# A three-layer graph network: a quad's dense units ahead of its sums on TensorE

## The diff under test

In the loop over the quads of a dense layer TensorE issues the quad's dense units first, then the quad's sums and the placing of the group before. The other engines' programs are the same.

```diff
                 for q in range(DENSE_QUADS):
                     g, a = QUAD[QUAD_AT[layer] + q]
+                    for u in units_at(q):
+                        dense_unit(layer, u)
                     sum_quad(QUAD_AT[layer] + q)
                     if a == 0 and q > 0:
                         place_group(g - 1)
-                    for u in units_at(q):
-                        dense_unit(layer, u)
```

## The program it belongs to

```python
def _gcn_conv(x, W, b, src, dst, norm, n_nodes):
    xw = x @ W
    msg = xw[src] * norm[:, None]          # norm = dinv[src] * dinv[dst]
    out = jax.ops.segment_sum(msg, dst, num_segments=n_nodes)
    return out + b
...
h = _gcn_conv(x, W1, b1, ...); h = _gcn_conv(h, W2, b2, ...); h = _gcn_conv(h, W3, b3, ...)
return _layernorm(x + h)
```

## Baseline

| | |
|---|---|
| time, median of 3 | 3112.7 us (3108.02 to 3112.72) |
| profiled execution, its own time | 3116.94 us |
| its span | 3115.1 us |
| TensorE matmul busy | 2235.5 us (72%) |
| VectorE busy | 1280.7 us (41%) |
| ScalarE busy | 485.0 us (16%) |
| GpSimd busy (issue of gathers) | 1861.6 us (60%) |
| mean granted clock of TensorE | 0.845 |

### Its profile

The page is one execution under the profiler, slowest core; times in us unless marked ns, Lnnn a source line. Parts: engine busy times, 40 slices in busy tenths (PEclk is TensorE's granted clock), DMA queues, the critical chain, the costliest instruction groups (busy, mean ns, idle before and its releaser), DMA issues. The chain is left out here.

```text
span 3115.1 us, 31014 instructions
## 1 busy us (share of the span) xinstructions
PE 2235.5 (72%) x10243; PEld 769.7 (25%) x10368; DVE 1280.7 (41%) x3261; ACT 485.0 (16%) x903; POOL 1861.6 (60%) x1958
## 2 busy tenths in 40 slices
PE   7535656656666656678887878887678778787875
PEld 6201211111121211222222222322222222232221
DVE  8213334333333333333333333334444445444466
ACT  1401212111121222101111111111111111111111
POOL 0366666666666666346666666665366666666662
PEclk9767777777887877889988989998799889898987
DMA  6666777677767677557777777777577777777784
GB/s 229 221 182 190 214 207 214 210 226 222 214 211 217 209 215 214 164 174 229 231 223 231 226 229 231 231 226 239 174 233 240 235 227 239 239 238 237 233 253 153
DMA packets 266284, 679.74 MB, mean 218 GB/s; under 512 B 45715, under 2 KB 89680, under 8 KB 264336
## 3 DMA queue, kind: packets, MB, share of 16 engines
q0 software_dynamic: 153840, 503.26, 54.8%
q1 hardware_dynamic: 112288, 174.52, 16.4%
HBM read 603.33 MB, written 74.28 MB: 218 GB/s over the span
## 5 line engine op out<-in xcount | busy, mean ns | idle before, releaser
L757 POOL DMA_INDIRECT ring<-y_dram,kept x1914 | 1837.5, 960 | 1114.3 <-issue 544.3
L968 PE MATMUL ps<-ring,onehot 128*32 128x512 f32 x3828 | 590.0, 664 | 27.4 <-issue 13.2
L1748 DVE SCALAR_TENSOR_TENSOR acc<-ps,acc 128x512 f32<-128x512 f32 x364 | 250.8, 689 | 557.3 <-remote 261.3
L1563 DVE TENSOR_TENSOR onehot<-ps,kept 128x128 f32<-128x128 f32 x483 | 137.7, 287 | 645.9 <-remote 460.5
L1058 PE MATMUL ps<-ring,onehot 128*128 128x512 bf16 x1262 | 335.8, 409 | 81.3 <-DVE acc L1748 44.1
L979 PE MATMUL ps<-onehot 128*128 128x512 f32 x324 | 203.0, 711 | 130.8 <-issue 107.5
L1003 PE MATMUL ps<-w,w_sb 128*128 128x512 f32 x376 | 214.2, 722 | 72.3 <-issue 54.9
L1058 PE MATMUL ps<-ring,w 128*128 128x512 bf16 x851 | 221.6, 403 | 52.9 <-DVE acc L1748 25.4
L1589 DVE SCALAR_TENSOR_TENSOR acc<-ps,mask,acc 128x512 f32 x324 | 228.3, 746 | 69.6 <-issue 66.6
L1229 ACT COPY onehot<-ps 128x512 f32<-128x512 f32 x162 | 94.8, 585 | 841.8 <-PE ps L968 407.5
L1058 PEld LDWEIGHTS ps<-ring,onehot 128*128 128x128 bf16 x1299 | 129.5, 103 | 293.4 <-issue 171.2
(11 more groups left out here) (251 smaller groups left out, 1571.4 us busy)
## 6 DMA issues: line engine op xcount, KB each, us to landing
ring<-y_dram,kept POOLq DMA_INDIRECT x1914, 4.1
y_dram<-acc SPq DMA_DIRECT2D x99, 256.0 KB
bias<-y_dram SPq DMA_DIRECT2D x96, 256.0 KB
a_dram<-ring SPq DMA_DIRECT2D x14, 1568.0 KB
onehot<-a_dram SPq DMA_DIRECT2D x168, 128.0 KB
w<-a_dram SPq DMA_DIRECT2D x112, 128.0 KB
acc<-in_x_dram SPq DMA_DIRECT2D x1, 12288.0 KB
y_dram<-acc SPq DMA_DIRECT2D x12, 1024.0 KB
```

What stands on the lines that cost most here:

```text
L757: pool.indirect_dma_start(ring[:, s, :], None, y_dram[layer], bass.IndirectOffsetOnAxis(ap=rows, axis=0)).then_inc(done, 16)
L968: mm = pe.matmul(ps[k * WIDE:(k + 1) * WIDE, g % BANKS, :], wide_hot[:, r, k, :], ring[:, r * CPQ + k, :], start=opens, stop=closes, tile_ ...
L1563: dve.tensor_tensor(wide_hot[:, n % RING_QUADS, :, :], iota_ps[:, 0:WIDE].unsqueeze(1).broadcast_to([P, CPQ, WIDE]), lo_f[:, c:c + CPW * ( ...
L1748: dve.scalar_tensor_tensor(out=rows, in0=ps[:, DENSE_BANKS[n % 2], :], scalar=0.5, in1=rows, op0=ALU.mult, op1=ALU.add).then_inc(dense_add ...
```

## A guess before measuring

In the dense layers TensorE and the gathers were taken to share the pace. Some 25 us in layer two and about 100 us in layer three, half taken off, left about 65 us: 3180 us, 8 times in 10 between 3118 and 3265.

## Timing with the edit

The kernel now needs 7.0% more time.

The changed kernel takes 3335.31 us (median of 8 runs, 3324.91 to 3340.27) against 3116.35 us of the kernel before on the same chip (8 runs): a ratio of 1.0701, 95% interval 1.0683 to 1.0718. It is slower by 7%, 219 us.

A forecast was written before the change was run, and what follows sets the result against it.

The forecast's parts named there:

- The direction and the mechanism: Dense layers: VectorE's answers to sums start one unit later against the unit waiting for its adds; slower, chance 0.78.
- Half of the added stalls was taken off: Dense layers: part of the added stalls is hidden where TensorE would have stopped anyway; half off leaves about 65 us.
- The stalls that were halved: Layer two's some 25 us and layer three's about 100 us, with the 39 existing stalls growing a little.
- Layer two was put at 25 us: Layer two: about 0.5 us lost in a group with a tile, more with two-unit quads; some 25 us in 48 groups.
- Layer three was put at 100 us ahead of the halving: Layer three, normalised tiles: a stall of 3 to 4 us at some 33 tiles gives about 100 us.
- The tile's term: Layer three: normalising takes VectorE 2.5 us more per tile, plus ScalarE waits; stalls at some 33 tiles, about 100 us.
- More where a quad has two units: Layer two: a larger loss than about 0.5 us per group, inside the some 25 us, without its own size.
- The strongest way to the other side: Sums waiting for gathered rows find a unit done ahead, VectorE keeps up: about 3100 us; faster by over 0.2%: 0.11.

## Looking back

### Why the prediction was right in direction and wrong in size

The main cause, outright: the change does not cost on TensorE. A unit may start only when VectorE has added the unit two before it, and in VectorE's unchanged program that add stands behind the answer to a quad's sums, the group's add, the finished tile and the split. With the sums behind the quad's units, the add starts one unit too late, and the units' waits for it grow from 191.9 to 387.3 us. With the adds alone moved ahead of that answer, and TensorE's new order kept, the kernel takes 1.002 times the time before instead of 1.0701; with the old order on TensorE and only the adds moved a quad later, it takes 1.0722.

The prediction said slower, by this mechanism, at 3180 us with 3118 to 3265 as the range. The time is 3335.31 us, above that range. Point by point:

- **The direction and the mechanism** held: the answers come one unit later against the unit that waits for the adds, and that wait, 192 us in all of both layers before, is 387 us after.
- **Half of the added stalls was taken off**, as hidden where TensorE would have stopped anyway. This step failed. The waits of the units grew by 195 us where the profile names the add, and by 23 us where it names no releaser (97.2 to 120.2). TensorE's waits ahead of sums and placings fell by 39 us (52.7 to 14.1): that much was hidden, about a fifth and not half. TensorE's own busy time grew by 33 us, at a granted clock of 0.91 where it was 0.93 in 300 us of layer two, and that took most of it back, so the profiled span grew by 209 us.
- **The stalls that were halved were too few as well**, 125 us in both layers together, against those 218 us. The three points that follow say where.
- **Layer two was put at 25 us.** It grew by 72 us from its first to its last unit. The 25 us came from one group without a split, where the add ended 4.94 us after the placing began. In a group of the changed kernel with a split and a finished tile, the add ended 9.96 us after (1800.41 to 1810.37), for two reasons the row could not show: the split's cast on ScalarE stands behind the scaling of the tile, and the signal of the sums reached VectorE late (last paragraph of this section). In both layers, the split is worth 0.017 of the time (the ratio is 1.0532 with the adds put ahead of the split alone, 1.0701 behind it), and the wait for the quad's sums 0.009 (1.002 with the adds ahead of the answer to them, 1.011 just behind it); neither was a term of the sum.
- **Layer three was put at 100 us ahead of the halving**, for the tile that is normalised there. It grew by 137 us. The tile's term was near: with TensorE as changed and the adds behind the tile rather than ahead of it, that layer took 81 us more. What was missing stands beside it: the split and the sums that are waited for.
- **"More where a quad has two units"** was named, inside the 25 us, with no price of its own. Behind such a quad the next unit needs the first of its two adds, and TensorE has no other unit in hand, only the sums and the placing: in one group of layer three the unit waited 7.41 us. Worked out from the traces, as the gap on TensorE between the end of a matmul and the next unit's first weight load, summed over both layers in us, the units of the quads alone (the two traces lack 125 and 124 of 10,368 matmul records, so some gaps are too large, in both alike):

```
                                       units   before   after
first unit behind a quad of two          52     123.5    191.1
second unit of a quad of two             52      74.7     76.6
other, two quads behind a group's add    72      39.8    169.7
other                                   148       2.8     16.2
```

The largest growth, 130 us, is the case that the prediction described, a lone unit two quads behind the quad with the group's add: 46 us in layer two and 84 us in layer three. That this comes near the 125 us of the sum before its halving is in part luck, as layer two was put too low and layer three too high. The units behind a quad of two add 68 us that had no price.

- **The strongest way to the other side**, that sums which wait for gathered rows find a unit done ahead of them while VectorE keeps up, came in part: the waits ahead of sums and placings did shrink, by the 39 us above, but VectorE did not keep up, with 111 waits of the units for its add instead of 46.

A sentence of the Trainium skill bears on the reading of layer two's group. Its page Perfetto Trace Analysis, section Tensor Engine Instruction (MATMUL, LD_WEIGHTS), says that the end of a matmul in a profile is estimated, and that the signal goes out once PSUM has acknowledged the last byte. This trace agrees that a recorded end is not the moment of the signal: sums that ended at 1800.48 by the record were answered by VectorE at 1803.36, though it had been idle for 5.61 us.

### What to carry to other kernels

When instructions change places on one engine, look at the in-order programs of the engines that answer it: the order of the answers has to change with it, or each answer queues behind one that now comes later. What counts is how much work the waiting engine has in hand, in instructions, between asking for an answer and needing it, against everything that stands ahead of that answer on its engine, with the waits for third engines in it, and counted in the worst case (here a quad with two units, a tile and a split) rather than in one tidy row. How much of the added waiting is hidden depends on the idle time that the engine which sets the pace has left to lose. With the adds moved only from ahead of the sums' answer to behind it, 132 us more of waiting for the add cost 28 us; in the change as a whole, 218 us more cost 209, as TensorE had only 53 us of waits ahead of sums and placings to lose and was busy 33 us longer besides.

### What the runs showed of the hardware that was not expected

TensorE's records run ahead of its signals, by microseconds and not by a constant. In one group of layer two of the changed kernel, sums that ended at 1805.12 by the record let GpSimd go on only at 1810.91, after 2.62 us without work, and VectorE, busy until 1810.37, at 1810.68; in one of layer three sums with a recorded end of 2567.23 (2566.16 and 1.07) were answered at 2567.29. Of the 230 sums of its two dense layers that VectorE answered after over 0.3 us of idling, 160 were answered within 0.1 us of the recorded end and 64 more than 1 us behind it. Whether the matmuls run later than recorded or the signals are held up is open; no run here was made for it. Either way a chain between two engines can be longer than the durations in the rows say. And an idle time of TensorE that the profile puts down to issue can be a wait: the 5.40 us ahead of the unit at 1810.52 are put down so, and it started 0.15 us behind the end of VectorE's add at 1810.37.
